# Cross-attention and mixture of experts: three load queues, ranks from the one-hots, a last down product in fp32, and two steps of layernorm 2 on VectorE

**Trace summary.** The page is one execution under the profiler, slowest core; times in us unless marked ns, Lnnn a source line. Parts: engine busy times, 40 slices in busy tenths (PEclk is TensorE's granted clock), DMA queues, the critical chain, the costliest instruction groups (busy, mean ns, idle before and its releaser), DMA issues.

```text
span 106.0 us, 2209 instructions
## 1 busy us (share of the span) xinstructions
PE 90.9 (86%) x660; PEld 84.0 (79%) x660; DVE 69.9 (66%) x233; ACT 54.6 (51%) x136; POOL 46.9 (44%) x85
## 2 busy tenths in 40 slices
PE   5889998998954779589999999999999999951990
PEld 5647887878754669488899999999999999842880
DVE  1393699897899776366585465575435798365971
ACT  0615689958939261346767566675757122203210
POOL 6246043988985777789921100000000087770000
PEclk9999999999999999999999999999999999999669
DMA  1999999930000123228800006433963113336014
GB/s 48 280 327 348 359 348 374 386 110 6 0 0 3 49 102 105 99 66 276 291 10 6 0 10 191 148 105 105 359 232 113 42 49 100 100 99 226 27 35 163
DMA packets 14267, 15.10 MB, mean 142 GB/s; under 512 B 1448, under 2 KB 13616, under 8 KB 14128
## 3 DMA queue, kind: packets, MB, share of 16 engines
q1 hardware_dynamic: 12896, 12.72, 36.3%
q0 software_dynamic: 768, 2.10, 6.2%
q10 hardware_dynamic: 592, 0.14, 0.6%
HBM read 8.92 MB, written 6.04 MB: 141 GB/s over the span
## 4 chain that ended last, share of the span: by engine, by line
PE 62%; DVE 7%; another core or an unknown queue 7%; ACT 6%; POOL 5%; DMA 5%; issue 4%; SPq 1%; DVEq 1%; ACTq 0%
PE bank L724 19%; PE bank L764 16%; PE bank L699 8%; DMA ctx_sb<-in_ctx_dram 5%; PE bank L563 4%; PE bank L671 3%; PE bank L737 3%; PE bank L578 3%; PE bank L570 2%; PE bank L605 2%; ACT hs L948 2%; POOL W L440 1%; DVE neg_max L1203 1%; DVE chosen L1267 1%
## 5 line engine op out<-in xcount | busy, mean ns | idle before, releaser
L465 POOL DMA_INDIRECT xin<-ys_rows,slot x8 | 8.0, 1004 | 28.5 <-DMA ys_rows<-ys 26.3
L764 PE MATMUL bank<-W,hT_hi 128*128 128x256 f32 (+1 forms) x94 | 18.7, 292 | 0.0
L764 PE MATMUL bank<-W,hT_lo 128*128 128x256 f32 (+1 forms) x47 | 14.8, 314 | 3.9 <-ACT hT_hi L1000 3.4
L764 PEld LDWEIGHTS bank<-W,hT_hi 128*128 128x128 f32 x94 | 15.4, 202 | 0.0
L724 PE MATMUL bank<-W,hsT_hi 128*128 128x256 f32 x64 | 10.6, 288 | 3.1 <-issue 1.6
L764 PEld LDWEIGHTS bank<-W,hT_lo 128*128 128x128 f32 x47 | 9.4, 200 | 4.5 <-ACT hT_hi L1000 3.6
L1388 DVE TENSOR_TENSOR hT_lo<-bank,hT_hi 128x256 fp32r<-128x256 f32 (+1 forms) x16 | 6.6, 413 | 7.8 <-ACT hT_hi L994 7.7
L440 POOL TENSOR_TENSOR W<-gu_raw,W 128x256 fp32r<-128x256 f32 x16 | 11.6, 749 | 0.0
L724 PEld LDWEIGHTS bank<-W,hsT_hi 128*128 128x128 f32 x64 | 8.5, 188 | 3.7 <-issue 1.8
L1000 ACT CAST hT_hi<-h 128x256 fp32r<-128x256 f32 (+1 forms) x9 | 3.4, 381 | 14.4 <-PE bank L764 8.1
L699 PE MATMUL bank<-hsT_hi,W 128*128 128x256 f32 x64 | 10.3, 282 | 0.0
(11 more groups left out here) (136 smaller groups left out, 220.6 us busy)
## 6 DMA issues: line engine op xcount, KB each, us to landing
gu_raw<-_ffn_expert_gate_up_dram SPq DMA_DIRECT2D x4, 512.0 KB, 7.5
xs_rows<-zeros SPq DMA_DIRECT2D x1, 1920.0 KB, 12.2
xin<-xs_rows SPq DMA_DIRECT2D x7, 256.0 KB, 4.5
ys_rows<-ys SPq DMA_DIRECT2D x7, 256.0 KB, 2.3
x_sb<-in_x_dram SPq DMA_DIRECT2D x4, 256.0 KB, 5.0
down_raw<-n_L_ffn_expert_down_dram SPq DMA_DIRECT2D x2, 512.0 KB, 8.1
gu_raw<-score_rows SPq DMA_DIRECT2D x1, 1024.0 KB, 4.8
out_dram<-x_sb SPq DMA_DIRECT2D x3, 256.0 KB, 2.2
```

Source lines behind the costliest of these rows:

```text
L465: nc.gpsimd.indirect_dma_start(out=yg[:, r, j], out_offset=None, in_=ys_rows, in_offset=bass.IndirectOffsetOnAxis(ap=slot[:, r, j:j + 1], ...
L764: last = nc.tensor.matmul(dsts[t][:, t * N:(t + 1) * N], a[:, k % 2, t], W[:, e, w], start=first, stop=end, skip_group_check=True)
```

**Starting point.**

| measure | value |
|---|---|
| median of 3 runs | 109.02 us (108.98 to 109.28) |
| profiled execution | 107.85 us, span 106.0 us |
| TensorE busy | 90.9 us (86%) |
| VectorE busy | 69.9 us (66%) |
| ScalarE busy | 54.6 us (51%) |
| GpSimd busy | 46.9 us (44%) |
| chain that ended last, by engine | PE 62%, VectorE 7%, unknown queue 7%, ScalarE 6%, GpSimd 5%, DMA 5% |

**Computes.**

```python
def reference(x, ctx, Wq, bq, Wk, bk, router_gate, expert_gate_up, expert_down):
    # x (4, 256, 256), ctx (4, 256, 128), all fp32; 8 experts, top 2, inner size 128
    q = einsum('bnc,dc->bnd', ctx, Wq) + bq
    k = einsum('bnc,dc->bnd', ctx, Wk) + bk
    attention = softmax(einsum('bnd,bmd->bnm', q, k))
    x = x + einsum('bln,bmn->blm', layernorm(x), attention)
    hs = layernorm(x).reshape(-1, 256)
    probs = softmax(hs @ router_gate.T)
    scores, ids = top_k(probs, 2); scores /= scores.sum(-1)
    # for each token and each of its two experts e:
    #   gate, up = (hs @ gate_up[e])[0::2], [1::2]
    #   y += score * ((up * silu(gate)) @ down[e])
    return x + y
```

**Modification.** Loads are issued from three engines: SyncE, ScalarE (two context batches) and GpSimd (biases). The one-hots are stored in bf16 and the ranks are counted from both of them, so their sum is no longer formed. The last expert's down product of batch 3 is taken once in fp32 from the unsplit operands. In layernorm 2 of batches 1 and 2 VectorE adds eps and forms -mean*rstd, and GpSimd only takes the power. The scores of batch 3 are stored transposed, element by element. The two gathered rows of a token are added in two separate steps. The order of the lists of all engines changes, with attention of batch 3 now among the first expert groups, and the output of batches 1, 2 and 3 is stored tile by tile. The diff, cut to its core:

```diff
-        score_rows = nc.dram_tensor("score_rows", [L, E], f32).ap()
+        score_rows = nc.dram_tensor("score_rows", [E, L], f32).ap()
...
-        is_top = sb("is_top", [P, 2, T, E])
+        is_top = sb("is_top", [P, 2, T, E], bf16)
...
-        chosen = sb("chosen", [P, ST, E], bf16)
...
-                sp.dma_start(score_rows.rearrange("(t q) e -> q t e", q=P), scores[:, 0, tiles(b)]).then_inc(score_rows_out, 16)
+                for t in range(LT):
+                    sp.dma_start(score_rows[:, t * P:(t + 1) * P].rearrange("e q -> q e"), scores[:, 0, b * LT + t],
+                                 allow_slow_non_contiguous=True).then_inc(score_rows_out, 16)
...
             load_ctx(0)
             load_x(0)
-            load_ctx(1)
             load_x(1)
-            load_ctx(2)
+            sp.dma_start(gate_sb[:], router_gate).then_inc(gate_in, 16)
+            load_ctx(3)
             load_x(2)
-            load_ctx(3)
             load_x(3)
...
+            store_ys(4)
             store_scores(3)
-            store_ys(4)
             load_scores(3)
             store_ys(5)
             store_ys(6)
             store_ys(7)
...
+            def power2(b):
+                pool.wait_ge(eps_added2[b], 1)
+                nc.gpsimd.tensor_tensor(rstd2[:, tiles(b)], var_eps2[:, tiles(b)], minus_half[:],
+                                        ALU.pow).then_inc(rstd2_ready[b], 1)
...
+            pool.dma_start(bias_sb[:, 0:1], bq.rearrange("(d o) -> d o", o=1)).then_inc(bias_in, 16)
+            pool.dma_start(bias_sb[:, 1:2], bk.rearrange("(d o) -> d o", o=1)).then_inc(bias_in, 16)
...
             inv_sqrt(0)
+            gu_lo(0)
             inv_sqrt(1)
-            inv_sqrt(3)
             inv_sqrt(2)
-            gu_lo(0)
+            inv_sqrt2(0)
+            neg_mean_rstd2(0)
+            neg_mean_rstd(1)
+            gu_lo(1)
+            gu_lo(2)
             down_lo(0)
-            inv_sqrt2(0)
-            gu_lo(1)
-            inv_sqrt2(1)
-            gu_lo(2)
+            power2(2)
+            power2(1)
+            gu_lo(3)
+            gu_lo(4)
             down_lo(1)
-            gu_lo(3)
             down_lo(2)
-            inv_sqrt2(2)
-            gu_lo(4)
             scatter(0)
...
-                earlier = [j for j in range(ST) if S0 + j < b * LT]
                 for a in SORTED:
                     if a <= b:
-                        pe.wait_ge(chosen_ready[a], 1)
-                own = range(b * LT - S0, b * LT - S0 + LT)
+                        pe.wait_ge(is_top_ready[a], 1)
                 cnt = bank(f"R{b}")[:, 0:(LT + 1) * E]
-                nc.tensor.matmul(cnt[:, 0:LT * E], before[:], chosen[:, own.start:own.stop].rearrange("q t e -> q (t e)"),
-                                 start=True, stop=False, skip_group_check=True)
-                for j in earlier:
-                    nc.tensor.matmul(cnt.rearrange("q (t e) -> q t e", e=E), ones[:],
-                                     chosen[:, j:j + 1].broadcast_to([P, LT + 1, E]), start=False, stop=False,
+                first = b * LT
+                for r in range(2):
+                    nc.tensor.matmul(cnt[:, 0:LT * E], before[:], is_top[:, r, tiles(b)].rearrange("q t e -> q (t e)"),
+                                     start=(r == 0), stop=False, skip_group_check=True)
+                    for j in range(S0, first):
+                        nc.tensor.matmul(cnt.rearrange("q (t e) -> q t e", e=E), ones[:],
+                                         is_top[:, r, j:j + 1].broadcast_to([P, LT + 1, E]), start=False, stop=False,
+                                         skip_group_check=True)
+                    nc.tensor.matmul(cnt[:, E:3 * E].rearrange("q (t e) -> q t e", e=E), ones[:],
+                                     is_top[:, r, first:first + 1].broadcast_to([P, LT, E]), start=False, stop=False,
                                      skip_group_check=True)
-                nc.tensor.matmul(cnt[:, E:3 * E].rearrange("q (t e) -> q t e", e=E), ones[:],
-                                 chosen[:, own.start:own.start + 1].broadcast_to([P, LT, E]), start=False, stop=False,
-                                 skip_group_check=True)
-                nc.tensor.matmul(cnt[:, 2 * E:3 * E], ones[:], chosen[:, own.start + 1], start=False, stop=True,
-                                 skip_group_check=True).then_inc(att_filled, 1)
+                    last = nc.tensor.matmul(cnt[:, 2 * E:3 * E], ones[:], is_top[:, r, first + 1], start=False, stop=(r == 1),
+                                            skip_group_check=True)
+                last.then_inc(att_filled, 1)
...
+            def last_down(k, t):
+
+                kind, e, b = GROUPS[k]
+                pe.wait_ge(h_ready, so_far(k, t))
+                nc.tensor.matmul(BANKS[ACC[b][t]][:, t * N:(t + 1) * N], h[:, k % 2, t], down_raw[:, e], start=False,
+                                 stop=True, skip_group_check=True).then_inc(down_filled, 1)
...
             wide_half(23, 0)
+            down_group(19)
+            wide_half(23, 1)
             down_group(20)
-            wide_half(23, 1)
             down_group(21)
+            last_down(23, 1)
             down_group(22)
-            down_group(23, 0)
-            down_group(23, 1)
+            last_down(23, 0)
...
-            act.dma_start(bias_sb[:, 0:1], bq.rearrange("(d o) -> d o", o=1)).then_inc(bias_in, 16)
-            act.dma_start(bias_sb[:, 1:2], bk.rearrange("(d o) -> d o", o=1)).then_inc(bias_in, 16)
-            act.dma_start(gate_sb[:], router_gate).then_inc(gate_in, 16)
+            for b in (1, 2):
+                act.dma_start(ctx_sb[:, tiles(b)], ctx_feats[b].rearrange("(t q) n -> q t n", q=P)).then_inc(ctx_in[b], 16)
...
             wide_h_hi(18)
             wide_silu(20)
             wide_h_hi(19)
             wide_silu(21)
+            wide_silu(22)
             wide_h_hi(20)
-            wide_silu(22)
+            wide_silu(23)
             wide_h_hi(21)
             wide_h_hi(22)
-            wide_silu(23)
-            wide_h_hi(23, 0)
-            wide_h_hi(23, 1)
...
+            def add_eps2(b):
+                dve.wait_ge(var2_ready[b], LT)
+                nc.vector.tensor_scalar(var_eps2[:, tiles(b)], mean_var2[:, tiles(b), 1], EPS, None,
+                                        ALU.add).then_inc(eps_added2[b], 1)
+
+            def neg_mean_rstd2(b):
+                dve.wait_ge(rstd2_ready[b], 1)
+                nc.vector.scalar_tensor_tensor(out=neg_mr2[:, tiles(b)], in0=mean_var2[:, tiles(b), 0], scalar=-1.0,
+                                               in1=rstd2[:, tiles(b)], op0=ALU.mult, op1=ALU.mult).then_inc(neg_mr2_ready[b], LT)
...
-                step(nc.vector.tensor_tensor(is_top[:, :, ts], expert_no[:, 0:2 * LT].rearrange("q (r t) e -> q r t e", r=2),
-                                             top_no[:, ts, 0:2].rearrange("q t (r o) -> q r t o", o=1).broadcast_to([P, 2, LT, E]),
-                                             ALU.is_equal))
-                if b in SORTED:
-                    nc.vector.tensor_tensor(chosen[:, ts.start - S0:ts.stop - S0], is_top[:, 0, ts], is_top[:, 1, ts],
-                                            ALU.add).then_inc(chosen_ready[b], 1)
+                nc.vector.tensor_tensor(is_top[:, :, ts], expert_no[:, 0:2 * LT].rearrange("q (r t) e -> q r t e", r=2),
+                                        top_no[:, ts, 0:2].rearrange("q t (r o) -> q r t o", o=1).broadcast_to([P, 2, LT, E]),
+                                        ALU.is_equal).then_inc(is_top_ready[b], 1)
...
             x1_stats(0)
+            evict_k(3)
+            evict_gate()
+            add_attention(2)
+            x1_stats(2)
             add_attention(1)
             x1_stats(1)
-            add_attention(2)
-            x1_stats(2)
-            evict_k(3)
             hs_lo(0)
+            add_eps2(2)
+            add_eps2(1)
+            largest(2)
+            onehots(2)
             largest(1)
             onehots(1)
-            largest(2)
-            onehots(2)
-            row_max(3)
+            neg_mean_rstd2(2)
+            logits_sum(0)
+            neg_mean_rstd2(1)
             ranks_of(1)
             ranks_of(2)
             first_tiles()
             places()
-            normalise_probs(3)
-            logits_sum(0)
+            largest(0)
+            gap_of(0)
+            onehots(0)
             tile_experts()
-            largest(0)
-            onehots(0)
-            gap_of(0)
             gate_h(0)
             scores_of(0)
...
+            make_h(12)
+            ht_lo(11)
+            make_h(13)
             scores_of(3)
-            ht_lo(10)
-            xt_lo(7)
-            make_h(11)
...
+            def combine_first(i):
+                j = S0 + i
+                dve.wait_ge(yg_in[2 * i], 16)
+                dve.wait_ge(shifted[j // LT], LT)
```

(296 more changed lines are left out.)

71 lines of the change are left out of this document (25 added, 46 removed).

**Outcome.** The kernel now needs 16.4% more time.

The changed kernel takes 126.53 us in the median of ten runs (124.41 to 129.90), the kernel before 109.0 us beside it. The ratio is 1.164, 95% interval 1.153 to 1.175: 17.5 us slower, where 106.0 us was forecast. The profiled execution took 127.36 us, its span is 125.2 us.

A forecast was written before the change was run, and what follows sets the result against it. TensorE was taken as the bound, busy 86% of the span, so only its gaps could be won. 109.02 - 2.6 (routing) - 0.4 (last down products) = 106.0 us, range 102.2 to 109.2.

The forecast's parts named there:

- the slower way: Batch 3's scores, formed later and stored element by element: store 6 us more, VectorE holding up wide groups, about 111 us; slower 0.17.
- The routing: Routing of sorted batches, about 17 to 36 us: shorter GpSimd and VectorE waits could save 3.1 us, counted as 2.6.
- The four small operations: VectorE in layernorm 2 gains two eps adds and two -mean*rstd, at 0.20 us each, costing 0.8 us.
- The stop of ScalarE at the end: ScalarE's 5.06 us stop between two splits, TensorE idle 3.38 us for it, stays near the same place.
- The 0.4 us of the last down product in fp32: Last down products lose two casts, two subtractions and four matmuls; 0.4 us of it counted on the path.

**Why the prediction was wrong.**

**The main cause.** The scores of batch 3 are stored element by element, and this store of 8 KB takes 10.9 us to land instead of 1.9. Put alone into the kernel before, it made that kernel 1.107 times as long (medians 119.83 against 107.22 us); with it alone taken out, the changed kernel's ratio fell from 1.164 to 1.07 by its fastest run (114.62 us against 106.26 to 107.40), to 1.09 by the medians (117.03 against 107.22). In the changed kernel ScalarE waits 13.97 us for a buffer behind it and TensorE stands still 12.25 us. Part of the rest is slower products after the stop: the granted clock was 1.00 (2.4 GHz) from 78 to 84 us and 0.50 (1.2 GHz) from 87.5 to 100.2 us, and four products that took 0.64 us ahead of the stop take 1.22 us right after it. In packets, the changed kernel moves 3064 under 512 B, with the scores by rows 1256: 1808 more, and 2048 elements in place of 256 rows make 1792. The Trainium skill says it in "DMA: Bandwidth & Descriptors", section "Rules for kernel authors": a non-contiguous last dimension lowers to one descriptor per element. The packet counts agree.

**The second cause is the later scores in an old order on SyncE.** The store of sorted group 5 stands behind the store of the scores, its wait and a broadcast of 1 MB. The kernel before has the broadcast ahead of this store too, but there it was issued at 73.78 us, 3.2 us before group 5 was ready (76.95); now the scores come so late that the broadcast starts when group 5 is ready or after it. With the scores by rows, and that one store issued ahead of the broadcast, the ratio went from about 1.07 to 1.034 (medians 112.86 against 108.59 us). Nor does another queue help while the store is slow: with it issued by ScalarE, and the broadcast by GpSimd, the kernel still took 120.68 us against 107.22, and in its trace a store of 256 KB took up to 9.7 us to land in place of 2.1, with TensorE standing 6.21 us behind it. The Trainium skill, "DMA: Bandwidth & Descriptors", section "Issuing engines are not separate DMA queues", says that DMAs run on the same 16 engines whichever engine started them; that trace agrees.

**The step that failed: the price and the chance of the slower way.** The prediction named this store as the strongest way to a slower kernel, put it at 6 us more and the kernel then at 111 us, and gave slower 17 in 100. The sum of the forecast (109.02 - 2.6 - 0.4) had no term for it. The store was rightly suspected, but it took 9 us more, and the wait that bound was another: the prediction let VectorE wait for the table of scores, while TensorE stood 12.25 us because ScalarE waited for a buffer of the sorted groups. (The table landed at 94.6 us, 0.7 us before that buffer came free, so it would have held VectorE up too.) What was overlooked is the slack. The scores are ready 4 to 6 us later than before (their store is issued at 77.34 us, with the rows put back at 75.83, before at 71.38), and in the kernel before the broadcast landed at 78.6 us (73.78 + 4.8) with the first scaling by it at 79.52. Timeline of the kernel before, 73 to 80 us:

```profile
73.78 0.40 SPq L365 DMA_DIRECT2D gu_raw<-score_rows  x1
76.95 4.58 SPq L341 DMA_DIRECT2D ys_rows<-ys  x3
...
79.52 0.69 DVE L1400 TENSOR_TENSOR up_s<-bank,gu_raw 128x256 f32<-128x256 f32 x1 [0.33 <-PE bank L699]
```

There was 0.9 us to hide 9 us in. Even the quick store comes too late for that: with the scores by rows and group 5 stored first, VectorE still waited 2.46 us for the table.

**The routing: 2.6 us were counted, at most 1 us of it is left at the first transpose of h, and none is seen at the end.** The prediction took waits of GpSimd and VectorE out of the chain that leads to the slots of the sorted rows; the slots are indeed computed earlier (last operation at 32.35 us, before at 33.71). Three parts failed.
- The four small operations that VectorE gains in layernorm 2 were taken as 0.20 us each. The two eps adds took 0.28 us together, but the two -mean\*rstd took 0.74 and 0.68 us. The changed kernel's timeline, 28 to 30 us:

```profile
28.46 2.13 POOL L451 TENSOR_TENSOR W<-gu_raw,W 128x256 fp32r<-128x256 f32 x3
28.47 0.74 DVE L1232 SCALAR_TENSOR_TENSOR neg_mr<-mean_var,rstd 128x2 f32<-128x2 f32 x1
...
29.24 0.68 DVE L1232 SCALAR_TENSOR_TENSOR neg_mr<-mean_var,rstd 128x2 f32<-128x2 f32 x1
```

  GpSimd subtracted weights all that time. With these steps back on GpSimd (and the scores by rows) the kernel took 115.35 us against 117.03, the fastest runs 114.20 against 114.62: no gain is shown.
- The gap was moved, not closed. TensorE starts the first up products at 29.66 us instead of 31.4, but the attention of batch 3, which had filled the wait for the first h (the inner activations of the first expert), is gone from there. The stretches of the kernel with the scores by rows, 30 to 42 us (length, busy time of PE, PEld, DVE, ACT and POOL, then PEclk, DMA share, GB/s):

```profile
30.00:33.30 3.30, 3.25 (x34) 3.04 (x34) 2.99 (x13) 3.26 (x7) 2.54 (x4) 1.00 0.00 0
33.30:36.70 3.40, 0.02 (x1) 0.06 (x1) 3.06 (x18) 1.31 (x4) 2.14 (x2) 0.81 0.11 39
36.70:42.00 5.30, 5.30 (x25) 5.30 (x26) 3.18 (x11) 2.85 (x9) 4.01 (x5) 0.50 0.30 104
```

  TensorE stands for 3.4 us, and the 5.3 us of work that follow run at 0.50 (1.2 GHz). In the changed kernel itself the clock is 0.50 from 29.6 to 35.0 us, after a stretch of narrow products (8 to 24 columns) that left it at 1.00 in the run above:

```profile
28.00:29.60 1.60, 1.40 (x23) 1.32 (x22) 1.60 (x4) 0.43 (x2) 1.60 (x3) 0.72 0.00 0
29.60:35.00 5.40, 5.40 (x32) 5.23 (x29) 4.90 (x26) 3.65 (x9) 3.62 (x6) 0.50 0.00 0
```

  There the up products take 5.33 us and the wait is 0.98 us. Both reach the first transpose of h between 36.1 and 36.7 us. The kernel before reached it at 39.63 us, but had by then done 2.6 us of batch 3's attention on TensorE (transposes 0.60, products 1.97), so the lead is 0.4 to 1 us.
- Where the attention stood was not the remedy: put back (scores by rows, group 5 ahead of the broadcast) it gave 113.63 us against 112.86 without.

**The stop of ScalarE at the end was taken to stay near its place.** It did not: of its two stops by an unnamed queue the long one (4.99 us before) moved to 39.7 us (5.33 us), the short one to 108 us (1.76 us). Their sum hardly changed (7.09 against 6.98), and TensorE stood 4.4 us behind the long one where it had stood 3.38, so they do not explain the 17.5 us.

**What stays open.** With both causes taken away the kernel is still 1.034 times as long as before. In that run's trace ScalarE has a stop of 6.34 us by an unnamed queue, VectorE waits 2.5 us for the later table, and the first wide product starts at 79.6 us; before it started at 77.1, with TensorE busy 0.8 us less until then. None of these was tried alone. The 0.4 us of the last down product in fp32 was not measured apart either.

**What to carry to other kernels.**

Price a DMA by its elements as well as its bytes: turning 8 KB round in the store cost 11 to 12 us, where the forecast hoped for 3 from all the rest. Before a transfer is made later or slower, read when its data is first used and which buffers are returned behind it in the same list; here the slack was under 1 us, and a buffer two groups back did the most harm. When work is moved out of a waiting place, ask what fills the place then: TensorE lost the time, and then its clock.

**What was not expected of the hardware.**

- A store of 8 KB in 4-byte elements takes 10 to 11 us to land from either engine tried (10.1 and 10.9 us for its two halves from SyncE, 10.2 us in the median from ScalarE). A store of 256 KB issued from SyncE while it is in flight took up to 9.7 us (slow store from ScalarE) and 10.4 us (slow store from SyncE, in the kernel before) in place of 2.1.
- A store of 256 KB issued right behind a broadcast of 1 MB from the same engine landed after 6.3 us (scores by rows) and 6.19 us (changed kernel).
- VectorE operations on 128x2 elements took 0.74 and 0.68 us while GpSimd ran tensor operations on fp32, where small ones take about 0.2 us. A reduction between the two, with GpSimd at the same work, took 0.18 us, so it doesn't befall every operation; the cause was not tested.
- In the run with the scores by rows the granted clock fell to 0.50 in the course of the 3.4 us in which TensorE stood idle (0.81 from 33.3 to 36.7 us); in the changed kernel it fell already during the narrow products ahead of the first up products (0.72 from 28.0 to 29.6 us), which the same products in that run did not bring about.
